# An attention whose scores are computed twice, the second time keys by queries, instead of turning its softmax weights

## The edit

In the first attention, q and k are held once, on partitions 0 to 23 of 64, the rest zero, but for row 32, where k has ones and q takes the negated maxima. The first scores serve the maxima alone. Small products with the identity turn the maxima into a row, ScalarE copies it into row 32 of q, and a second product, keys on partitions and 512 queries wide, gives scores less the maximum. ScalarE's exponential of these is the moving operand of the sums with the values, whose 97th column is ones, so that row 96 of the result is the sum of the weights. Its reciprocal is spread over 96 partitions by a product with ones, and VectorE multiplies. There are no turns of the weights or of the result.

In the state-space part, two of the ten products that GpSimd takes from VectorE (steps 45 and 80) move to steps 49 and 83, four gathers move to earlier steps, the identity product that starts the image sum moves ahead of the last two totals, and eight warming products stand at its end.

```diff
-POOL_C = [34, 37, 45, 58, 61, 80, 87, 90, 93, 94]
+POOL_C = [34, 37, 49, 58, 61, 83, 87, 90, 93, 94]
-... BACK_AT = {g: kt for kt, g in enumerate([69, 70, 71, 72, 80, 82, 84, 85])}
+... BACK_AT = {g: kt for kt, g in enumerate([69, 70, 71, 72, 79, 80, 81, 82])}
@@ state-space part, TensorE
                 if g == 0:
                     project_z(2)
+                if g == STEPS - 1:
+                    pe.wait_ge(scan_done, STEPS - 1)
+                    pe.wait_ge(pre_done, 1)
+                    pe.matmul(img_ps[0][0:C], ident[0:C, 0:C], img, start=True, stop=False)
...
-            pe.wait_ge(scan_done, STEPS - 1)
-            pe.wait_ge(pre_done, 1)
-            pe.matmul(img_ps[0][0:C], ident[0:C, 0:C], img, start=True, stop=False)
             total(STEPS - 1)
...
             last_tile(1, 1)
+            keep_warm(8, half(crep, 0))
@@ first attention, TensorE
-            keep_warm(WARM_L1[0], ps_v)
             pe.wait_ge(q_done, 1)
             pe.wait_ge(k_done, 1)
+            pe.wait_ge(ones_set, 5)
             def scores(t):
                 if t >= 2:
-                    pe.wait_ge(p_done, t - 1)
+                    pe.wait_ge(nmx_done, t - 1)
                 for h in range(2):
-                    rows = slice(HP * h, HP * (h + 1))
-                    mm = pe.matmul(ps_s[:, t % 2, bass.ts(h, HALF)], q1[rows, bass.ts(t, P)], k1[rows, bass.ts(h, HALF)],
-                                   start=True, stop=True)
+                    mm = pe.matmul(ps_s[:, t % 2, bass.ts(h, HALF)], q1[:, bass.ts(t, P)], k1[:, bass.ts(h, HALF)], start=True, stop=True)
-            def turn_weights(t): ...
-            def weighted(t): ...
-            def turn_out(t): ...
+            def tops(b):
+                pe.wait_ge(nmx_done, 4 * (b + 1))
+                if b:
+                    pe.wait_ge(top_done, 1)
+                for t in range(4):
+                    mm = pe.matmul(ps_v[0:1, bass.ts(t, P)], nmx1[:, 4 * b + t:4 * b + t + 1], ident[:, :], start=True, stop=True)
+                mm.then_inc(top_mm, 1)
+            def turned_scores(n):
+                b, m = divmod(n, KT)
+                ...
+                if m == 0:
+                    pe.wait_ge(top_done, b + 1)
+                if n >= 2:
+                    pe.wait_ge(pT_done, n - 1)
+                pe.matmul(half_t(n), k1[:, bass.ts(m, P)], q1[:, bass.ts(b, HALF)], start=True, stop=True).then_inc(st_mm, 1)
+            def weighted(n):
+                b, m = divmod(n, KT)
+                pe.wait_ge(pT_done, n + 1)
+                ...
+                pe.matmul(sums[b][0:C + 1], v1[:, m, :], pT1[:, n % PT_RING, :], start=m == 0, stop=m == KT - 1).then_inc(pv1_mm, 1)
+            def spread_recs(b):
+                pe.wait_ge(rec_done, b + 1)
+                pe.wait_ge(nmx_done, KT)
+                pe.matmul(ps_s[0:C, b, 0:HALF], ones1[:, :], rec1[:, b, :], start=True, stop=True).then_inc(rec_mm, 1)
+            for t in range(6):
+                scores(t)
+            tops(0)
+            scores(6)
+            turned_scores(0)
+            turned_scores(1)
+            scores(7)
+            for n in range(2 * KT):
+                weighted(n)
+                if n + 2 < 2 * KT:
+                    turned_scores(n + 2)
+                if n == 3:
+                    tops(1)
+                if n == KT + 1:
+                    spread_recs(0)
+            spread_recs(1)
@@ ScalarE
+            take_tops(0)
+            for n in range(2 * KT):
+                act.wait_ge(st_mm, n + 1)
+                if n >= PT_RING:
+                    act.wait_ge(pv1_mm, n - PT_RING + 1)
+                nc.scalar.activation(pT1[:, n % PT_RING, :], half_t(n), ACT.Exp).then_inc(pT_done, 1)
+                if n == 5:
+                    take_tops(1)
+                if n == KT:
+                    take_sums(0)
+            take_sums(1)
@@ VectorE
+            def invert(b):
+                dve.wait_ge(pv1_mm, KT * (b + 1))
+                dve.reciprocal(rec1[:, b, :], (ps_u, ps_v)[b][C:C + 1, :]).then_inc(rec_done, 1)
+            def residual(b):
+                ...
+                dve.tensor_tensor(o1[:, b, :], o1[:, b, :], ps_s[0:C, b, 0:HALF], ALU.mult).then_inc(scaled_done, 1)
+                ...
+                dve.scalar_tensor_tensor(x[:, bass.ts(b, HALF)], x1[:, bass.ts(b, HALF)], mean[:, :], o1[:, b, :], ALU.add, ALU.add).then_inc(x2_done, 1)
+                dve.wait_ge(x2_done, b + 1)
+                stats(1, x, b)
             for t in range(KT):
-                ...
+                top(t)
+            for b in range(2):
+                invert(b)
+                residual(b)
```

More of the change, by code:

```diff
@@ L52 @@
 WOVEN = [True, False]
-WARM_L1 = [0, 4, 0]
+TOP_ROW, PT_RING = 32, 3
 TILE_COUNT = TURNS * TILES
@@ L71 @@
 BC_AT = {31 + TILES * h + j: (h, j) for h in range(2) for j in range(TILES)}
-FEAT_AT, BACK_AT = {58 + 2 * n: n for n in range(KT // 2)}, {g: kt for kt, g in enumerate([69, 70, 71, 72, 80, 82, 84, 85])}
+FEAT_AT, BACK_AT = {58 + 2 * n: n for n in range(KT // 2)}, {g: kt for kt, g in enumerate([69, 70, 71, 72, 79, 80, 81, 82])}
 PRE_AT = {82 + 4 * h + k: (h, k) for h in range(2) for k in range(4)}
@@ L1357, in attention @@
         k1 = sb("t_k1", [2 * HP, L])
[L1358 to L1364, removed]
+        v1 = sb("t_v1", [P, KT, C + 1])
+        nmx1 = sb("t_nmx1", [P, KT])
+        ones1 = sb("t_ones1", [1, C])
+        rec1 = sb("t_rec1", [1, 2, HALF])
+        pT1 = sb("t_pT1", [P, PT_RING, HALF])
+        o1 = sb("t_o1", [C, 2, HALF])
         qa = sb("t_qa", [P, L])
@@ L1389, in attention, with half_t @@
         yb_bank = [ps_s[:, 1, 0:HALF], ps_s[:, 1, HALF:L]]
+        def half_t(n):
+            return ps_t[:, bass.ts(n % 2, HALF)]
         def unit_bank(layer, n):
@@ L1413, in attention @@
         nmx_done = sem("t_nmx_done")
-        p_done = sem("t_p_done")
-        pT_mm = sem("t_pT_mm")
+        ones_set = sem("t_ones_set")
+        top_mm = sem("t_top_mm")
+        top_done = sem("t_top_done")
+        st_mm = sem("t_st_mm")
         pT_done = sem("t_pT_done")
-        o_mm = sem("t_o_mm")
+        pv1_mm = sem("t_pv1_mm")
         rec_done = sem("t_rec_done")
+        rec_mm = sem("t_rec_mm")
         o_done = sem("t_o_done")
-        oT_mm = sem("t_oT_mm")
+        scaled_done = sem("t_scaled_done")
         x2_done = sem("t_x2_done")
@@ L1532, in _ @@
                 mm.then_inc(v_mm, 1)
-            keep_warm(WARM_L1[0], ps_v)
             pe.wait_ge(q_done, 1)
             pe.wait_ge(k_done, 1)
+            pe.wait_ge(ones_set, 5)
+            sums = [ps_u, ps_v]
             def scores(t):
                 if t >= 2:
-                    pe.wait_ge(p_done, t - 1)
+                    pe.wait_ge(nmx_done, t - 1)
                 for h in range(2):
-                    rows = slice(HP * h, HP * (h + 1))
-                    mm = pe.matmul(ps_s[:, t % 2, bass.ts(h, HALF)], q1[rows, bass.ts(t, P)], k1[rows, bass.ts(h, HALF)],
-                                   start=True, stop=True)
+                    mm = pe.matmul(ps_s[:, t % 2, bass.ts(h, HALF)], q1[:, bass.ts(t, P)], k1[:, bass.ts(h, HALF)], start=True, stop=True)
@@ L1544, in scores @@
                 mm.then_inc(s_mm, 1)
[L1546 to L1550, removed]
-                    pe.wait_ge(v_done, 2)
[L1552 to L1580, removed]
@@ L1581, in _ @@
-            weighted(KT - 1)
-            turn_out(KT - 2)
-            turn_out(KT - 1)
+            def tops(b):
[7 more added lines that the diff above has]
+                b, m = divmod(n, KT)
+                if n == 0:
+                    pe.wait_ge(v_done, 2)
+                if m == 0:
[3 more added lines that the diff above has]
+                pe.matmul(half_t(n), k1[:, bass.ts(m, P)], q1[:, bass.ts(b, HALF)], start=True, stop=True).then_inc(st_mm, 1)
@@ new lines, in weighted @@
+            def weighted(n):
+                b, m = divmod(n, KT)
+                pe.wait_ge(pT_done, n + 1)
+                if n == KT:
+                    pe.wait_ge(top_done, 2)
+                pe.matmul(sums[b][0:C + 1], v1[:, m, :], pT1[:, n % PT_RING, :], start=m == 0, stop=m == KT - 1).then_inc(pv1_mm, 1)
[3 more added lines that the diff above has]
+                pe.matmul(ps_s[0:C, b, 0:HALF], ones1[:, :], rec1[:, b, :], start=True, stop=True).then_inc(rec_mm, 1)
@@ L1733, in _ @@
         def _(pool):
+            pool.memset(q1[HP:2 * HP, :], 0.0).then_inc(ones_set, 1)
+            pool.wait_ge(ones_set, 1)
+            pool.memset(k1[HP:2 * HP, :], 0.0).then_inc(ones_set, 1)
+            pool.wait_ge(ones_set, 2)
+            pool.memset(k1[TOP_ROW:TOP_ROW + 1, :], 1.0).then_inc(ones_set, 1)
+            pool.wait_ge(ones_set, 3)
+            pool.memset(v1[:, :, C:C + 1], 1.0).then_inc(ones_set, 1)
+            pool.wait_ge(ones_set, 4)
+            pool.memset(ones1[:, :], 1.0).then_inc(ones_set, 1)
+            pool.wait_ge(ones_set, 5)
```

(36 more changed lines are left out.)

## The computation

```python
def _L1_conv_ref(x, Wq, Wk, Wv):        # x: 4 images, 96 channels, 32 x 32
    xf = x.reshape(n, c, h * w)
    q = jnp.einsum('oc,ncl->nol', Wq, xf)          # 24 x 1024
    k = jnp.einsum('oc,ncl->nol', Wk, xf)
    v = jnp.einsum('oc,ncl->nol', Wv, xf)          # 96 x 1024
    scores = jnp.einsum('nol,nom->nlm', q, k)
    mask = jax.nn.softmax(scores, axis=-1)
    feat = jnp.einsum('ncm,nlm->ncl', v, mask)
    return feat.reshape(n, c, h, w)
...
x = x + _L0_conv_ref(_gn(x), ...)
x = x + _L1_conv_ref(_gn(x), ...)
x = x + _L2_conv_ref(_gn(x), ...)
x = x + _L3_conv_ref(_gn(x), ...)
```

## The kernel as it stood

| | |
|---|---|
| time, median of 3 runs | 546.63 us (546.22 to 547.77) |
| profiled execution | 547.22 us, span of the slowest core 545.4 us |
| TensorE busy over the span | 480.7 us, 88% |
| VectorE, ScalarE, GpSimd busy | 424.5, 296.2, 339.3 us |
| last product of the state-space part on TensorE ends | 388.54 us |
| first product of the second block | 392.63 us |
| granted TensorE clock, 385 to 390, 390 to 395, 395 to 400, 400 to 405 us | 1.00, 0.52, 0.80, 1.00 |
| first scores of the first attention start | 400.24 us |
| last statistics of its residual | 436.39 us, for 0.69 us |

### Profiler output for the unedited kernel

How to read it: one execution, slowest core, us unless ns; L and a number is a source line. 1 busy time by engine, 2 the same in 40 slices (tenths; PEclk the granted TensorE clock), 3 DMA queues, 4 the chain that set the end, 5 groups by cost and what they waited for, 6 DMA issues and landing times. The chain is left out here.

```text
span 545.4 us, 8781 instructions; the slowest of 8 cores (538.9 to 545.4 us)
## 1 busy us (share of the span) xinstructions
PE 480.7 (88%) x3322; PEld 220.7 (40%) x3322; DVE 424.5 (78%) x424; ACT 296.2 (54%) x561; POOL 339.3 (62%) x223
## 2 busy tenths in 40 slices
PE   5988898989988887999879886997699899998996
PEld 4442222212222222353112221342367777886883
DVE  2586999999999999999999999899444355544641
ACT  1488786684465564845765443344254338652463
POOL 4552999769968999999959999897100060000400
PEclk9999899999999999999969999999899999999898
DMA  5605964945696795798748589891060000000000
GB/s 147 171 4 128 238 152 120 213 100 145 151 204 163 178 219 151 169 200 223 179 114 187 139 164 201 193 242 44 10 233 1 1 2 2 2 1 0 2 3 14
DMA packets 22186, 65.59 MB, mean 120 GB/s; under 512 B 5072, under 2 KB 7184, under 8 KB 21888
## 3 DMA queue, kind: packets, MB, share of 16 engines
q1 hardware_dynamic: 21120, 63.38, 48.8%
q0 software_dynamic: 768, 1.57, 1.3%
q10 hardware_dynamic: 256, 0.08, 0.1%
HBM read 63.51 MB, written 1.51 MB: 119 GB/s over the span
## 5 line engine op out<-in xcount | busy, mean ns | idle before, releaser
L1059 POOL TENSOR_TENSOR m_dBx<-m_dtx,m_brep 128x1024 f32<-128x1024 f32 x95 | 222.1, 2361 | 37.3 <-DVE m_hst L1198 22.0
L823 ACT ACTIVATE m_dA<-m_dt,m_aneg 128x512 f32<-128x512 f32 x180 | 119.0, 684 | 119.4 <-DVE m_hst L1202 91.5
L1202 DVE TENSOR_TENSOR_SCAN m_hst<-m_dA,m_dBx 128x1024 f32<-128x1024 f32 x60 | 136.9, 2281 | 2.4 <-ACT m_dA L823 1.9
L506 PE MATMUL m_crep<-m_bcs,m_pickf 64*64 64x512 f32 x712 | 99.3, 632 | 33.8 <-DVE m_hst L1178 33.7
L564 PE MATMUL m_acc<-m_hst,ident 64*64 64x512 f32 (+1 forms) x768 | 124.1, 616 | 3.7 <-DVE m_hst L1178 2.5
L1178 DVE TENSOR_TENSOR m_hst<-m_hst,m_crep 128x1024 f32<-128x1024 f32 x86 | 103.0, 1198 | 4.1 <-PE m_crep L506 3.8
L1744 POOL COPY t_xw<-t_xnp 97x100 f32<-97x100 f32 (+2 forms) x66 | 15.9, 293 | 100.0 <-DVE t_xnp L1870 100.0
L564 PEld LDWEIGHTS m_acc<-m_hst,ident 64*64 64x64 f32 (+1 forms) x768 | 33.6, 138 | 82.1 <-issue 69.5
L506 PEld LDWEIGHTS m_crep<-m_bcs,m_pickf 64*64 64x64 f32 x712 | 19.3, 132 | 100.3 <-DVE m_hst L1178 80.4
L1209 DVE TENSOR_TENSOR_SCAN m_hst<-m_dA,m_hst,m_dBx 128x512 f32<-128x512 f32 x30 | 38.5, 1283 | 1.1
L1205 DVE TENSOR_TENSOR_SCAN m_hst<-m_dA,m_dBx 128x512 f32<-128x512 f32 x30 | 36.4, 1215 | 0.0
(11 more groups left out here) (266 smaller groups left out, 708.0 us busy)
## 6 DMA issues: line engine op xcount, KB each, us to landing
m_brep<-bc SPq DMA_DIRECT2D x190, 256.0 KB, 5.2
m_crow<-bc SPq DMA_DIRECT2D x20, 256.0 KB, 5.9
t_table<-in_table SPq DMA_DIRECT2D x1, 1526.0 KB, 9.8
t_table<-in_table SPq DMA_DIRECT2D x1, 1045.5 KB, 12.0
feat<-m_fe SPq DMA_DIRECT2D x4, 192.0 KB, 6.3
m_hst<-in_w_in SPq DMA_DIRECT2D x1, 672.0 KB, 5.9
m_cw<-in_convw SPq DMA_DIRECT2D x1, 672.0 KB, 7.8
m_wout<-in_wout SPq DMA_DIRECT2D x1, 576.0 KB, 8.8
```

The costliest lines, as they stand in the source:

```text
L506: return pe.matmul(dst[LO * i:LO * i + LO], pickf[rows, at, i:i + 1].broadcast_to([LO, LO]), half(bcs[rows, t, :], h), start=True, stop=True)
L823: nc.scalar.activation(dA_half(q), half(dt[:, i % DT_RING, :], h), ACT.Exp, scale=aneg[:, t, j, s:s + 1]).then_inc(dA_done, 1)
L1059: pool.tensor_tensor(dBx[:, g % B_RING, :], dtx[:, i % DTX_RING, :], brep[:, g % R_RING, :], ALU.mult).then_inc(dBx_done, 1)
L1202: dve.tensor_tensor_scan(out, dA[:, a:a + L], inp, 0.0, ALU.mult, ALU.add).then_inc(scan_done, 1)
```

## On the chip

Run time went up by 3.1%.

The changed kernel takes 563.98 us in the median of 8 runs (563.28 to 565.0), the kernel before 547.18 us beside it (546.0 to 548.04): ratio 1.0309, 95% interval 1.0296 to 1.0323, 16.8 us slower.

The account below looks back on a forecast made before the run. The prediction took TensorE to bound the first attention. From 546.6 us it added 10.8 there and took off 1.0 for the identity product, 1.2 for warming and 0.4 for moved products and gathers: 554.8 us, range 551.3 to 557.3.

Parts of the forecast that it names:

- That last point: First scores of the first attention: both products on the same 64 rows, 1.7 us a pair instead of 1.08.
- the price of a product in the alternation: First attention, second scores and weighted sums: 16 products each at 0.85 us per 512 columns, 13.7 us for each group.
- the tail: End of the first attention, after the last sum: reciprocal, second spread, product, residual and statistics, near 3 us.
- the moved identity product: End of the state-space part: identity product moved ahead, so the last total starts 1.0 us earlier.
- the warming: Before the first attention: added warming products fill TensorE's idle time; norm and q and k products gain 1.2 us.
- the moved products and gathers: State-space part: the moved GpSimd products and gathers were put at a gain of 0.4 us.
- Forecast for the stage: First attention, first scores to last statistics: 47.6 us, 10.8 more than before, with 44.6 us of TensorE.
- The rival of the forecast: First attention: full-width products overlap at 0.54 us per 512 columns, TensorE needs about 30 us, kernel near 541; faster 0.07.
- the 0.62 of the forecast: First scores of the first attention: loss in us per block when a pair goes from 1.08 to 1.7 us.

## Afterwards

### Why the prediction was wrong: right side and place, 9 us too small in the first attention

The forecast was 554.8 us, slower with a chance of 0.89; the measured time is 563.98 us, above the upper bound of 557.3.

**The main cause, foreseen in kind.** The first attention was bound by TensorE, and the change gives TensorE more to do there. From the first scores to the last statistics the stage went from 36.15 to 56.98 us, while the rest of the kernel changed by a few microseconds. TensorE's three large groups went from 32.9 to 49.4 us. The 64 turns that were removed had cost 8.7 us; the second scores that replace them are sixteen products of 512 columns and take 17.6 us. Both are 8192 columns, but a turn of 128 columns, recorded as one matmul instruction, costs 1.06 ns a column, and a product, recorded as two, 1.68 ns even at its best (0.86 us for 512). The weighted sums, 6144 columns before and 8192 after, went from 15.5 to 17.4 us. The first scores, 8.7 us as pairs on separate rows, take 14.4 us once both products use the same 64 rows. That last point was forecast from one line, and it holds: with this alone made in the kernel before, the stage took 41.96 us and the kernel 552.88 us against 548.04 (ratio 1.0095, 1.0064 to 1.0126); and in the changed kernel with the pairs put back and four warming products between them, the four cores that kept their clock had a stage of 51.9 to 52.0 us, though on the other four cores the clock fell to half and the kernel as a whole took 594 us (595 without the warming products, where it fell on all eight).

**First step that failed: the price of a product in the alternation.** All 512-column products of the changed attention were taken at 0.85 us, from a product that stood among others of its own shape. That is their price only beside products of the same row shape (six pairs in 10.49 us). The second scores, on 64 rows, alternate with the sums, on 128 rows, and there each product takes 1.04 us, the next weights not being loaded under the running one. With q and k padded by zeros to 128 rows, and nothing else changed, each takes 0.86 us, the stage 4.95 us less, and the kernel 560.34 us. The Trainium skill has the rule, in TensorEngine Tiling (Array Packing), Key Properties: changing the tiling mode, and not just the tile, drains TensorE. The traces agree, at about 0.18 us a product in the alternation, 5 us in all.

**Second step that failed: the tail.** Some 3 us were allowed for a reciprocal, a product, the residual and the statistics behind the last sum. The last three take 0.68, 0.75 and 0.69 us, which leaves under 1 us for the reciprocal of the row of sums. It took 3.36 us. The kernel before had divided 128 sums at a time on 128 partitions, in 0.15 us; one row of 512 on a single partition costs 6.6 ns for each column, start-up included. The term was put in without a row of a reciprocal of that length. TensorE idles 3.4 us meanwhile, and the granted clock falls to half behind it: on five of the eight cores early enough that the second spread takes 2.02 us instead of 1.09, on all so that the warming products take about 3.0 us or more instead of 1.8 and the next norm 3.9 to 4.3 us instead of 3.25. With a copy in its place (0.69 us), which leaves the division out, the clock held, the stage took 53.39 us, the norm 3.21, and the kernel 560.24 us. The Trainium skill, in VectorE: DVE Perf Modes, First, the fixed hardware budget, says that the reciprocal is an iterative division with a repeat count of 8; the trace shows a ratio of 4.9 to the copy of the same row, start-up included.

**What was given back.** Forecast: 1.0 us from the moved identity product, 1.2 from the warming, 0.4 from the moved products and gathers. The first is right: from VectorE's last product to the gate, 3.53 us became 2.43. The warming does hold the clock (1.00 where it was 0.52), but the stretch from gate to scores gains 0.9 us: the new memsets run on GpSimd at that time, and the normalization beside them takes 1.30 us instead of 0.81. With the state-space changes alone, and so without the memsets, that stretch gained 1.4 us. The q and k products, which the forecast counted as partly at the low clock on their 1.99 us, still take 1.98; the gain lies ahead of them. The third was too small: the state-space changes alone made the kernel 3.9 us faster (ratio 0.9929, 0.9905 to 0.9952), so some 1.4 us come from the moves, within the uncertainty of the measurement.

**The sum.** Forecast for the stage was +10.8 us, measured +20.8. The missing 10.0 are 5.0 of shape changes, 2.7 of the reciprocal itself and 0.9 of the spread at half clock behind it. The other 1.4 us no experiment assigns; by the trace they are TensorE's work once more, which takes 50.9 us with both spreads where 44.6 were forecast: the spreads take 2.1 us and not 1.7, the first scores 14.1 and not 13.7, and the rest is small. The norm adds 0.7. The last stretch is 2.3 us longer in the median core of the profiled executions, but it takes either about 102.5 or about 105 us in both kernels; the longer value goes with 6.8 us of granted clock 0.50 between 510 and 537 us (two cores before, six after). That the change makes this more frequent is not shown, and this part isn't laid to it.

The rival of the forecast, full-width products of 512 columns that overlap at 0.54 us each, would have given 541 us; no such overlap appears on the same rows, where each takes 0.86 us or more.

### What to carry to other kernels

Where TensorE bounds a stage, multiply the columns by the price of that kind of product: sixty-four turns of 128 columns cost 8.7 us, and the sixteen products of 512 columns that stood in for them, as many columns, 17.6, of which 13.8 without any change of shape. Price each product beside its neighbour: products on different 32-row strips run side by side, products that alternate between 64 and 128 rows pay 0.18 us at each change, and padding the smaller with zeros cost nothing that shows in this stage. A softmax that leaves its sums as one row pays for every column of the division on a single partition: before such a rewrite, look for a row of that operation in that shape.

### What the runs showed of the hardware that was not expected

- The granted clock can stay at half under continuous work. With the first scores on 32-row strips TensorE was idle for 0.47 us at 395.4 us (core 5), the clock fell to 0.50 at about 397.7 us, and it stayed there for over 30 us with TensorE recorded busy throughout; the kernel took 595 us. With four warming products added, four cores kept the clock and four lost it, though until then all eight ran the same instructions with the same gaps. The kernel before ran the same pairs, with turns and sums between them, at 1.00.
- A memset on GpSimd beside VectorE's normalization of 96 x 1024 from one tile to another stretched the latter from 0.81 to 1.30 us. That holds on all eight cores; with the state-space changes alone, and no added memsets, it took 0.81 us. The Trainium skill, in SBUF — State Buffer, 🔬 SBUF: two separate sides, describes one pair of ports that a GpSimd instruction and a VectorE instruction in a 2-port mode share under an exclusive lock, so that one waits until the other has ended. The trace agrees that the two disturb each other; whether by waiting or by slowing can't be read from it.
- A pair of score products on separate rows, recorded at 1.06 us, seems to have held one change of row shape. With full-width scores in the kernel before, the way from a pair to the turns is 1.91 us, which is two products of 0.86 and about 0.19 for the change, and before it was 1.05, which is one and the change. By this sum the pair side by side cost no more than a single product, and the loss was 0.86 us a block (4.80 us instead of 3.95), not the 0.62 of the forecast.
